# Four-layer graph network: a tile's own rows transposed by DMA instead of by TensorE, and two projection buffers

### What does this kernel compute?

```python
def layer(h, src, dst, Wl, bl, Wr):                  # h: 6250 x 256
    summed = segment_sum(h[src], dst, 6250)          # neighbours
    mean = summed / maximum(degree, 1)[:, None]
    return mean @ Wl.T + bl + h @ Wr.T               # h @ Wr.T: the node's own row

h0 = relu(normalised(x) * gamma + beta)
x1 = layernorm(x + layer(h0, ...))
h  = relu(layer(x1, ...)); h = relu(layer(h, ...)); h = layer(h, ...)
out = layernorm(x1 + h)
```

### Which lines change?

The four products with the identity, the PSUM tile `ps_root`, ScalarE's copy out of it and the float16 identity are gone. ScalarE's queue issues, for each job, one transposing DMA from the tile's rows in `h_dram` straight into `root_t`. It stands in the table of slots at the projection two jobs earlier plus 2 slots or later, and in each layer not before slot 34 (in the first, slot NT + 28); the layer's first one waits for all rows of that layer to be in DRAM. The PSUM that became free gives `ps_proj` a second buffer, so a projection waits for VectorE's reads of the one two jobs earlier.

```diff
-TURN_AT, ROOT_AT, Y_AT, SQRT_AT = -8, -5, 4, 10
+TURN_FIRST, TURN_FROM, TURN_AFTER, Y_AT, SQRT_AT = NT + 28, 34, 2, 4, 10
...
+def turn_slot(n):
+    layer, order = JOBS[n].layer, JOBS[n].order
+    free = JOBS[n - 2].slot + TURN_AFTER if n > 1 else 0
+    return max(free, layer * SLOTS + (TURN_FROM if layer else TURN_FIRST) + order)
+
+TURN_AT = {turn_slot(n): JOBS[n] for n in range(len(JOBS))}
...
-        self.ps_root = ps("f_ps_root", [P, 2, KH, P])
-        self.ps_proj = ps("f_ps_proj", [P, 2, D])
+        self.ps_proj = ps("f_ps_proj", [P, 2, 2, D])
...
     def tensor(self, pe, prep):
-        def turn(job):
-            wait(pe, self.root_out, job.n)
-            for k in range(KH):
-                for part in range(2):
-                    last = nc.tensor.matmul(self.ps_root[:, part, k, :],
-                                            self.hp[:, job.layer % 2, job.tile, part, k * P:(k + 1) * P],
-                                            sh.ident16[:], start=True, stop=True)
-            last.then_inc(self.turned, 1)
...
-            wait(pe, self.y_done, job.n)
+            wait(pe, self.y_done, job.n - 1)
...
-                    pe.wait_ge(self.root_out, job.n + 1)
+                    pe.wait_ge(self.root_in[job.even], 16 * (job.n // 2 + 1))
...
-                        last = nc.tensor.matmul(self.ps_proj[:, side, :], own[:, part, k, :],
+                        last = nc.tensor.matmul(self.ps_proj[:, job.even, side, :], own[:, part, k, :],
...
     def scalar(self, act, prep):
+        def turn(job):
+            if job.n == 0:
+                act.wait_ge(prep.total_ready, 1)
+            if job.order == 0:
+                act.wait_ge(self.h_out, 16 * (NT // PT + NT * job.layer))
+            wait(act, self.proj_done, job.n - 1)
+            act.dma_start_transpose(self.root_t[:, job.even].rearrange("p c k n -> p (c k) n"),
+                                    self.h_dram[job.layer][job.tile * P:(job.tile + 1) * P, :]
+                                    ).then_inc(self.root_in[job.even], 16)
...
-            if now - ROOT_AT in JOB_AT:
-                job = JOB_AT[now - ROOT_AT]
-                act.wait_ge(self.turned, job.n + 1)
-                wait(act, self.proj_done, job.n - 1)
-                nc.scalar.activation(self.root_t[:, job.even], self.ps_root[:], ACT.Copy).then_inc(self.root_out, 1)
+            if now in TURN_AT:
+                turn(TURN_AT[now])
```

More of the change, by code:

```diff
@@ L100, in __init__ @@
         self.ident = mem.sb("ident", [P, P])
-        self.ident16 = mem.sb("ident16", [P, P], F16)
         self.ones = mem.sb("ones", [P, P])
@@ L467 @@
 TAIL = max(JOB_AT) - LAYERS * SLOTS + 24
-assert len(JOB_AT) == len(JOBS)
+assert len(JOB_AT) == len(JOBS) == len(TURN_AT)
+assert all(slot < job.slot for slot, job in TURN_AT.items())
 assert all(JOBS[layer * NT + PAIR_JOBS[layer][p] - 1].slot - layer * SLOTS < slot
@@ L568, in __init__ @@
         self.w_in = sem("f_w_in")
-        self.turned = sem("f_turned")
-        self.root_out = sem("f_root_out")
+        self.root_in = [sem(f"f_root_in{b}") for b in range(2)]
         self.proj_done = sem("f_proj_done")
@@ L695, in body @@
                 now = layer * SLOTS + slot
-                if now - TURN_AT in JOB_AT:
-                    turn(JOB_AT[now - TURN_AT])
                 for c in chunks_at(layer, slot):
@@ L842, in neighbours @@
                 dve.wait_ge(self.proj_done, n + 1)
-                nc.vector.scalar_tensor_tensor(out=y, in0=self.ps_proj[:, 0, :],
+                nc.vector.scalar_tensor_tensor(out=y, in0=self.ps_proj[:, b, 0, :],
                                                scalar=self.c_sum[:, layer, job.tile:job.tile + 1],
@@ L848, in own @@
                 dve.wait_ge(self.y_part, n + 1)
-                nc.vector.scalar_tensor_tensor(out=y, in0=self.ps_proj[:, 1, :],
+                nc.vector.scalar_tensor_tensor(out=y, in0=self.ps_proj[:, b, 1, :],
                                                scalar=self.c_root[:, layer:layer + 1], in1=y, op0=ALU.mult,
@@ L1092, in __init__ @@
         self.banks = [fast.ps_gather[:, b].rearrange("p k n -> p (k n)") for b in range(2)] + [
-            fast.ps_root[:].rearrange("p c k n -> p (c k n)"), fast.ps_proj[:].rearrange("p s d -> p (s d)")]
+            fast.ps_proj[:, b].rearrange("p s d -> p (s d)") for b in range(2)]
         self.count_ps = self.banks[3][:, 2 * P:2 * P + WC * (GD + 1)]
@@ L1189, in gpsimd @@
         pool.wait_ge(self.made, 4)
-        nc.gpsimd.tensor_copy(sh.ident16[:], sh.ident[:]).then_inc(self.made, 1)
         nc.gpsimd.memset(sh.ones[:], 1.0).then_inc(self.made, 1)
@@ L1206, in gpsimd @@
         nc.gpsimd.memset(self.place, 0.0).then_inc(self.made, 1)
-        pool.wait_ge(self.made, 10)
+        pool.wait_ge(self.made, 9)
         for q in range(GD):
@@ L1221, in turn @@
             last.then_inc(self.turned, 1)
-        pe.wait_ge(self.made, 7)
+        pe.wait_ge(self.made, 6)
         pe.wait_ge(self.lo_ready, 1)
@@ L1254, in place_degrees @@
     def place_degrees(self, pe):
-        pe.wait_ge(self.made, 10 + GD * GD)
+        pe.wait_ge(self.made, 9 + GD * GD)
         pe.wait_ge(self.group_deg_ready, 1)
@@ L1438, in vector @@
             if it == 3:
-                dve.wait_ge(self.made, 9)
+                dve.wait_ge(self.made, 8)
                 dve.wait_ge(self.copied, 4)
```

### What does the profiler show before the change?

How to read it: one execution, slowest core, us unless ns; L and a number is a source line. 1 busy time by engine, 2 the same in 40 slices (tenths; PEclk the granted TensorE clock), 3 DMA queues, 4 the chain that set the end, 5 groups by cost and what they waited for, 6 DMA issues and landing times.

```text
span 2032.8 us, 54175 instructions
## 1 busy us (share of the span) xinstructions
PE 1909.4 (94%) x22424; PEld 1711.6 (84%) x22424; DVE 1056.6 (52%) x3845; ACT 472.0 (23%) x949; POOL 1314.4 (65%) x1351
## 2 busy tenths in 40 slices
PE   1488999999998899999999999999999999999998
PEld 0267999999997699999999899999999798999997
DVE  8977878888884233333343233343333244444444
ACT  4744545555552000101111010010011011111111
POOL 3115777777771477777773577777772777777771
PEclk9988999999998899999999999999999999999999
DMA  7126666676765656666664666665674576676672
GB/s 270 64 100 229 196 238 223 198 254 201 247 215 187 223 182 245 242 205 230 245 208 177 228 225 204 245 244 190 242 248 170 190 258 223 235 262 233 229 262 59
DMA packets 136176, 433.50 MB, mean 213 GB/s; under 512 B 28128, under 2 KB 85088, under 8 KB 128000
## 3 DMA queue, kind: packets, MB, share of 16 engines
q1 hardware_dynamic: 72528, 256.80, 33.6%
q0 software_dynamic: 63408, 173.23, 27.9%
HBM read 342.17 MB, written 87.75 MB: 211 GB/s over the span
## 4 chain that ended last, share of the span: by engine, by line
PE 87%; DMA 4%; issue 4%; DVE 3%; ACT 1%; POOL 1%; SPq 0%; DVEq 0%
PE f_ps_agg L683 60%; PE f_ps_proj L652 12%; PE f_ps_gather L671 9%; PE f_ps_build L593 3%; DMA f_msg<-f_h_dram,chunk_src 2%; PE f_ps_root L632 2%; DMA f_res<-in_x_dram 1%; DMA f_res<-f_x_dram 1%; PE f_ps_gather L1240 0%; DVE p_stats L1377 0%; DVE f_hp L1394 0%; ACT f_hp L1288 0%; POOL f_a L1196 0%; DMA f_a<-in_edges_dram,p_start_i 0%; DVE f_hot_key L616 0%
## 5 line engine op out<-in xcount | busy, mean ns | idle before, releaser
L812 POOL DMA_INDIRECT f_msg<-f_h_dram,chunk_src x1308 | 1279.7, 978 | 600.1 <-issue 341.5
L683 PE MATMUL f_ps_agg<-f_a,f_hp 128*128 128x256 f16 x11760 | 1536.1, 273 | 0.6 <-ACT f_a L604 0.6
L683 PEld LDWEIGHTS f_ps_agg<-f_a,f_hp 128*128 128x128 f16 x11760 | 1054.5, 98 | 104.9 <-ACT f_a L604 1.0
L825 DVE TENSOR_SCALAR f_hot_dst<-iota,chunk_dst 128x82 f16<-128x82 f16 (+38 forms) x1308 | 326.3, 263 | 321.7 <-PE f_ps_gather L671 312.1
L671 PE MATMUL f_ps_gather<-f_hot_dst,f_msg 128*128 128x83 f16 (+40 forms) x6432 | 397.5, 187 | 25.9 <-DMA f_msg<-f_h_dram,chunk_src 21.3
L671 PEld LDWEIGHTS f_ps_gather<-f_hot_dst,f_msg 128*128 128x128 f16 x6432 | 359.2, 97 | 53.0 <-issue 29.1
L604 ACT ACTIVATE f_a<-f_ps_build 128x392 f16<-128x392 f32 x480 | 234.7, 497 | 236.9 <-PE f_ps_build L593 225.4
L843 DVE SCALAR_TENSOR_TENSOR f_y<-f_ps_proj,f_c_sum,vec 128x256 f32<-128x256 f32 x196 | 94.4, 481 | 325.0 <-PE f_ps_proj L652 325.0
L747 ACT ACTIVATE f_root_t<-f_ps_root 128x512 f16<-128x512 f32 x196 | 116.5, 594 | 555.2 <-PE f_ps_root L632 555.1
L593 PE MATMUL f_ps_build<-f_hot_key,f_hot_lo 128*128 128x196 f16 x960 | 198.8, 263 | 25.5 <-DVE f_hot_lo L619 13.5
L616 DVE TENSOR_TENSOR f_hot_key<-iota_wide,key_t 128x392 f16<-128x392 f16 x480 | 169.6, 353 | 31.2 <-PE f_ps_build L593 29.5
(11 more groups left out here) (120 smaller groups left out, 743.6 us busy)
## 6 DMA issues: line engine op xcount, KB each, us to landing
f_a<-f_a_dram SPq DMA_DIRECT2D x45, 3136.0 KB
f_a_dram<-f_a SPq DMA_DIRECT2D x15, 3136.0 KB, 11.4
f_msg<-f_h_dram,chunk_src POOLq DMA_INDIRECT x1308
f_h_dram<-f_hp SPq DMA_DIRECT2D x147, 128.0 KB
f_hp<-in_x_dram SPq DMA_DIRECT2D x7, 896.0 KB, 13.9
f_h_dram<-f_hp SPq DMA_DIRECT2D x7, 896.0 KB
f_res<-in_x_dram SPq DMA_DIRECT2D x49, 128.0 KB
f_x_dram<-f_res SPq DMA_DIRECT2D x49, 128.0 KB
```

The source lines that it names most:

```text
L683: last = nc.tensor.matmul(self.ps_agg[:, strip.slot, k, :], self.hp[:, strip.layer % 2, h, part, k * P:(k + 1) * P], self.a_sb[:, strip.sl ...
L812: pool.indirect_dma_start(out=self.msg[:, m % RING, :], out_offset=None, in_=self.h_dram[layer], in_offset=bass.IndirectOffsetOnAxis(ap=sh ...
L825: nc.vector.tensor_scalar(self.hot_dst[:, m % HOT_RING, 0:CHUNK_WIDTH[c]], sh.iota[:, 0:CHUNK_WIDTH[c]], sh.chunk_dst[:, c:c + 1], None, A ...
```

### How long did it take before?

| | |
|---|---|
| time, median of 3 runs | 2033.62 us |
| profiled execution, own time | 2034.56 us |
| its span in the profile | 2032.8 us |
| TensorE matmuls, busy | 1909.4 us, 94% |
| VectorE, busy | 1056.6 us, 52% |
| ScalarE, busy | 472.0 us, 23% |
| GpSimd, busy | 1314.4 us, 65% |
| granted TensorE clock, mean | 0.984 |
| DMA, mean rate over the span | 213 GB/s |
| products that turn tiles (line 632), share of the chain that ended last | 2% |

### What happened to the run time?

New time over old: 1.0132, so slower.

The kernel became slower: 2059.53 us (median of 4 runs: 2051.76, 2052.15, 2066.92 and 2072.83) against 2034.07 us for the kernel before, a ratio of 1.0132 with a 95% interval of 1.0100 to 1.0165. The prediction was 1989 us with a range of 1976 to 2045 us. The profiled execution took 2052.15 us, so the profile shows one of the two quicker runs, and its span is 18 us longer than that before, where the medians differ by 25 us.

What follows compares the result with a forecast made beforehand. TensorE was taken to bound the kernel where the change acts: 2033.6 - 43 (turns) - 5 (second projection buffer) + 3 (waits for transfers) = 1989 us, with a range of 1976 to 2045 us.

Steps and rivals of the forecast that it cites:

- Every turn is 0.22 us of TensorE's stream, 196 of them are 43 us off the path: In TensorE's stream, the four products turning a tile take about 0.22 us; all 196 turns are on the path, saving 43 us.
- The second projection buffer gives 5 us: At the projections, TensorE need not wait for VectorE's reads of the last one; 5 us of 9.7 us of waits counted.
- The ScalarE copy ran beside TensorE and is worth nothing: On ScalarE, removing the 0.6 us copy gains nothing, as it ran beside TensorE.
- 3.4% of the DMA engines' time, 10% if turning makes it three times dearer, and aggregation still sets the pace: On the DMA engines, 25.7 MB added is 3.4% of the span; turning three times dearer takes 61.5% to about 72%.
- 8 to 9 us remain for a transpose, and 3 us for all that may wait: Between a transpose's issue and its own projection 8 to 9 us remain; waits near layer ends cost 3 us in all.
- The rival: Slow transposes beside strip loads and gathers land late, half a microsecond per job, 98 us, about 2083 us; slower: chance 0.20.
- Its other half, gathers held up: In the rival, transposes also hold up the gathers, for which TensorE already waits 21.3 us; no separate size given.

### Why was the prediction wrong?

**The outcome.** The change made the kernel 25 us slower (2059.5 against 2034.1 us), where it was to become 45 us faster. The work that it takes away is worth 22 us and not 48: the changed kernel with all of the new transfers but the first two left out took 2011.9 us. The 196 transposing transfers cost 48 us and not 3, and that is the main cause. About half of it is turning in the DMA engines (25 us: plain transfers of the same bytes in as many packets took 2034.2 us). About half of the other 22 us is that they land after TensorE wants them: a third buffer, which issues each one a job earlier, took 11 us off the plain transfers (2023.0 us), and 18 us off the transposes (2041.6 us). The last 11 us were not taken apart; they are nearly all in the first layer.

**"Every turn is 0.22 us of TensorE's stream, 196 of them are 43 us off the path."** The size was right: a strip with four turns became 0.89 us shorter. That every one is on the path was not. In the kernel with the transfers left out the first layer became 12.0 us shorter, about its 49 turns (10.8 us), but the other three gained 10.8 us together instead of 32. There GpSimd issues its 327 gathers of a layer one every 1.26 us without a pause, 411 us of a layer of 449, and the stretch has the same length when TensorE has less to do. TensorE's waits for gathers went from 21.3 to 39.3 us. That GpSimd sets the pace is read from these rows; no run made the gathers faster. The sign was in the page before:

```profile
L812 POOL DMA_INDIRECT f_msg<-f_h_dram,chunk_src x1308 | 1279.7, 978 | 600.1 <-issue 341.5
```

Each of 1308 gathers takes 978 ns, and 341.5 us of the idle time between them are put down to "issue", which means that GpSimd waited for nothing that the profile shows; 0.98 us and the 0.3 us between two of them are the true cost of one. GpSimd's busy share of 65% hides that.

**"The second projection buffer gives 5 us."** The 9.7 us of waits for VectorE's reads were gone in every trace with two buffers. The longest, 7.7 us, stood in the last strip of the first layer. With the transfers left out, TensorE waited 5.1 us there for another result of VectorE instead, the zeros and ones by which it adds up gathered rows, and the strip became 3.9 us shorter, of which its six turns are 1.3; so this wait was worth about 2.6 us, an estimate. In the changed kernel it waited 4.8 us for a transpose there. The second buffer was not run alone.

**"The ScalarE copy ran beside TensorE and is worth nothing."** True of the copy, but the issue that replaces it was left out. It holds ScalarE's queue for 1.21 us at the median, where the copy took 0.6 (duration in ns: least, median, most):

```profile
L743 ACTq DMA_TRANSPOSE f_root_t<-f_h_dram x196: 1205/1211/2445, 163.3 to 2034.3; - x196
```

In the first layer ScalarE also copies the counts that TensorE builds. TensorE waited 24.8 us for those copies after the change, 11.8 before and 9.5 with no transfers, and strips 3 to 13 of that layer, which gain 7.9 us without transfers, gained nothing. Not all of this is the issue: 7.0 of the 24.8 us are one wait after a strip's store that a transpose had slowed. With plain transfers, which hold the queue as long, it was 17.9 us. How much the issue costs was not run alone.

**"3.4% of the DMA engines' time, 10% if turning makes it three times dearer, and aggregation still sets the pace."** As a mean this was close: transposes took 7.7%, and the three queues 75% where 72% was forecast. But of the 13.6 points more, 4.9 are the gathers, which move the same bytes, and a mean over the span says nothing on the microseconds in which a strip is moved. The prediction had one figure for the new traffic and none for what it does to the others. From 189 to 199 us, where a strip is stored, the store's queue moved 0.78 MB with a transpose under way and 3 MB with a plain transfer or none.

**"8 to 9 us remain for a transpose, and 3 us for all that may wait."** This is the step that failed by most: in place of the 3 us the transfers cost 48. TensorE waited 31.4 us in ten stalls. The time at hand was a little more than said, 10 to 12 us in the six stalls of strips 7 and 10; the time of a transpose was taken as short and never worked out. A strip's load fills the 16 DMA engines for some 9 us in each strip of layers 2 to 4, and after a transpose issued just behind it the own products start up to 15 us later. Where they are wanted 14 us or more after the issue, nothing happens there; in strips 7 and 10 they are wanted within 12 us, at the same step of the table in each layer.

**The clock.** In or right behind each of the four waits of over 4 us for a transpose, TensorE's clock falls to half. The one that began at 990.5 us, in the changed kernel (stretch in us and its length; busy us of TensorE, its weight loads, VectorE, ScalarE and GpSimd; granted clock, DMA share, GB/s):

```profile
990.00:995.00 5.00, 0.65 (x7) 0.34 (x6) 0.00 (x0) 0.00 (x0) 3.78 (x5) 1.00 1.13 144
995.00:1000.00 5.00, 5.00 (x41) 3.87 (x40) 2.23 (x7) 0.00 (x0) 3.42 (x5) 0.66 0.87 265
```

TensorE was idle for 4.35 us, and the clock then fell from 2.4 to 1.2 GHz for 3.4 us at 995.6. In the whole trace after, such stretches make up 90.8 us, before 66.0 us; 25 us more at half speed are at most 12 us of work, an estimate. So a stall can cost more than its own length.

**The rival.** The prediction named slow transposes beside strip loads and gathers as the way to the other side, at 2083 us, and gave slower a chance of 20%. That is what happened, at half its price of half a microsecond per job (48 us over 196 jobs), and not evenly: up to 5 us in ten jobs, 14 us in the one strip whose store a transpose slowed, and the rest not taken apart. Its other half, gathers held up, is seen in their packets (32.8% of the DMA engines' time against 27.9%) but hardly in TensorE's waits for them (25.4 us against 21.3).

### What carries over to other kernels?

Before moving work from a busy engine to DMA, look up when in the schedule the transfer is issued, and what the largest transfer in flight is at that time; its whole length, not the mean share of the queues, has to fit between issue and use. An engine at 65% can be the pace of a stage: divide the stage by the number of its instructions, gaps put down to "issue" included, before counting on a gain elsewhere. And a change that removes work and adds traffic is best tried in parts: without the traffic, with the same packets of a plain kind, and with one more buffer.

### What did the runs show of the hardware?

- A transposing DMA slows what runs beside it. With plain packets of the same number and size, 1 gather packet took over 1.5 us, with transposes 382; strip packets of 25,088 bytes, 0.94 us as a rule, took up to 6.7 us, and 13 us in the run with three buffers. Both of these fell on strips being stored to DRAM; on loads no packet took over 2.5 us in those two traces. The Trainium skill, "DMA: Bandwidth & Descriptors", in "Rules for kernel authors", says that a transpose next to ordinary DMAs needs nothing; that is said of what has to be kept apart, and in time these runs show a price.
- Packets of the three queues alternate: while a strip loads, each of the 16 engines begins about one strip packet, one gather and one packet of the transpose in each microsecond. The Trainium skill, "DMA: Bandwidth & Descriptors", in "Queues, rings and completion order", has the engine go round its queue rows packet by packet; by that rule smaller strip packets should let the transpose through sooner, and with packets of 3,584 bytes its rate did rise from 10 to 17 packets a microsecond to 30 to 85. But the waits stayed (31.5 us against 31.4), so with transposes the turns of the queues are not all that sets the landing. With plain transfers the one trace has 22.9 us against 23.7, but it is of the longest of five runs, and the median fell by 8 us.
- In layers 2 to 4 the first packet of a transpose came 1.3 to 2.0 us after its issue in the 39 that were issued 20 us or more after a strip's load, and 3.8 to 4.6 us after it in the 33 issued within 5 us of one. Why was not tried.
